# A graph-attention layer on one core: 32-bit transposes of the denominators' accumulators, weighed by VectorE, in place of matmuls with a joining matrix

**Profiler page.** One profiled execution on the slowest core, in us unless ns is written; L12 is line 12 of the kernel. 1 busy time (PEld: TensorE's weight loads), 2 busy tenths in 40 slices (PEclk: granted clock), 3 DMA queues, 4 the chain that ended last, 5 costly groups with the idle time before them and its releaser, 6 DMA issues.

```text
span 776.4 us, 14631 instructions
## 1 busy us (share of the span) xinstructions
PE 730.4 (94%) x5892; PEld 342.4 (44%) x5892; DVE 726.5 (94%) x1281; ACT 678.6 (87%) x437; POOL 46.7 (6%) x55
## 2 busy tenths in 40 slices
PE   2766998899999999999999999999999999999996
PEld 2632333354445544454444544454445544544444
DVE  4899999899999999999999999999999999999964
ACT  2899999698999799998999899989999899979601
POOL 2100000000000003000000003000020003000100
PEclk9998999999999999999999999999999999999997
DMA  9979999899999999999999999999999999998100
GB/s 249 421 309 373 379 390 387 350 367 344 390 408 420 405 385 406 409 420 374 389 410 420 404 386 404 412 420 383 368 410 422 408 383 397 421 419 314 29 1 16
DMA packets 46869, 279.47 MB, mean 360 GB/s; under 512 B 12048, under 2 KB 12176, under 8 KB 14032
## 3 DMA queue, kind: packets, MB, share of 16 engines
q1 hardware_dynamic: 44448, 270.84, 88.1%
q0 software_dynamic: 2208, 7.60, 2.6%
q10 hardware_dynamic: 144, 0.07, 0.0%
HBM read 276.33 MB, written 2.16 MB: 359 GB/s over the span
## 4 chain that ended last, share of the span: by engine, by line
PE 79%; DMA 1%; ACT 1%; issue 1%; DVE 1%; ACTq 0%; POOLq 0%; DVEq 0%
PE bank L1005 52%; PE bank L1016 13%; PE bank L930 7%; PE bank L1030 4%; PE bank L940 2%; PE bank L1032 1%; DMA rows<-sd_rows 1%; ACT signs L405 1%; PE bank L1080 0%; DVE feat L680 0%; ACT below L471 0%; PE bank L1073 0%; DVE below L689 0%; ACT bits L418 0%; ACT packs L412 0%
## 5 line engine op out<-in xcount | busy, mean ns | idle before, releaser
L405 ACT ACTIVATE signs<-ring,sc 128x4096 fp8e4<-128x4096 int32 x128 | 474.8, 3709 | 0.0
L1005 PE MATMUL bank<-masks,feat 128*128 128x512 fp8e4 x2048 | 470.1, 384 | 2.0 <-issue 2.0
L1005 PEld LDWEIGHTS bank<-masks,feat 128*128 128x128 f16 x2048 | 191.9, 99 | 272.5 <-issue 64.0
L689 DVE TENSOR_SCALAR below<-rows,neg_d 128x1024 uint8<-128x1024 f32 x416 | 280.0, 749 | 3.7 <-DMA rows<-sd_rows 0.4
L716 DVE SCALAR_TENSOR_TENSOR masks<-nibbles,below 128x512 int32<-128x512 int32 x256 | 159.6, 686 | 4.2 <-ACT below L471 3.1
L722 DVE SCALAR_TENSOR_TENSOR masks<-nibbles,masks 128x512 int32<-128x512 int32 x256 | 159.5, 687 | 0.0
L1016 PE MATMUL bank<-masks,den_w 128*2 128x512 fp8e4 x2048 | 122.0, 380 | 0.0
L471 ACT ACTIVATE below<-rows,sd 128x1024 int8<-128x1024 f32 x96 | 106.7, 1149 | 6.6 <-DMA rows<-sd_rows 6.6
L930 PE MATMUL bank<-signs,weigh 128*32 128x512 fp8e4 x1024 | 68.3, 384 | 10.6 <-ACT signs L405 7.8
L412 ACT ACTIVATE packs<-bank,sc 128x512 uint16<-128x512 f32 x64 | 43.8, 684 | 34.5 <-PE bank L930 34.2
L1016 PEld LDWEIGHTS bank<-masks,den_w 128*2 128x2 f16 x2048 | 42.8, 83 | 52.7 <-issue 1.1
(11 more groups left out here) (141 smaller groups left out, 259.0 us busy)
## 6 DMA issues: line engine op xcount, KB each, us to landing
ring<-in_adj SPq DMA_DIRECT2D x128, 2048.0 KB, 12.6
rows<-sd_rows POOLq DMA_DIRECT2D x7, 512.0 KB, 11.1
feat<-in_x SPq DMA_DIRECT2D x4, 512.0 KB, 5.4
big<-in_x POOLq DMA_DIRECT2D x8, 256.0 KB, 11.7
out_x<-big POOLq DMA_DIRECT2D x7, 256.0 KB, 7.7
out_x<-big SPq DMA_DIRECT2D x2, 128.0 KB, 2.8
sd_rows<-sdT ACTq DMA_DIRECT2D x1, 64.0 KB, 7.0
w<-in_L_gnn_W SPq DMA_DIRECT2D x2, 16.0 KB, 3.1
```

What stands on the lines that cost most here:

```text
L405: nc.scalar.activation(signs_p[:, s % 2], slots[:, s], ACT.Sign, bias=minus_half, saturate=False).then_inc(signed, 1)
L689: ins = nc.vector.tensor_scalar(below8[:, below0(c) + t, :], s_rows[:, n], neg_d[:, j:j + 1], 120.0, ALU.is_le, ALU.mult)
L1005: ins = nc.tensor.matmul(acc[k][h][:, :], feats[:, k, tile_of(c, t), :], masks8[:, h, k, t, :], start=(c == 0 and t == 0), stop=(c == NC - ...
```

**Old kernel.**

| what | value |
|---|---|
| time, median of 3 runs | 774.28 us (773.52 to 776.19) |
| profiled execution: time, span | 778.17 us, 776.4 us |
| TensorE busy over the span | 730.4 us (94%) |
| VectorE busy over the span | 726.5 us (94%) |
| ScalarE busy over the span | 678.6 us (87%) |
| TensorE busy from 200 to 700 us | 100.00 of each 100 us |
| VectorE busy from 200 to 700 us | 97.00 to 98.28 of each 100 us |
| ScalarE busy from 200 to 700 us | 92.11 to 95.49 of each 100 us |
| granted TensorE clock from 200 to 757 us | 1.00 |

**Task.**

```python
h = jnp.maximum(_layernorm(x, axis=-1), 0.0)          # x: 8192 x 64
Wh = h @ W                                            # W: 64 x 64
e = (Wh @ a[:64, 0])[:, None] + (Wh @ a[64:, 0])[None, :]
e = jnp.where(e > 0, e, 0.2 * e)
scores = jnp.where(adj > 0, e, -9e15)                 # adj: 8192 x 8192, int32
out = x + jax.nn.elu(jax.nn.softmax(scores, axis=1) @ Wh)
```

**Change tried.** The joining matmul of each 128 columns of `den_sb` (two columns out, summed over the four pairs of rows by the matrix `merge_den`) is replaced by a 32-bit transpose, 128 columns out. `round_pe` comes after it as before. In `end_round` the four transposes stand behind all eight `merge` matmuls rather than between them. VectorE multiplies eight values of each transposed tile (two masks, two places, high and low) with a factor in `row_d`, which now has a high and a low column, and adds the eight with one reduction.

```diff
-            make(nc.gpsimd.tensor_tensor(den_k[:, 0:2, :], parts[:, :, 0, 0:2], parts[:, :, 1, 0:2], ALU.add))
-            make(nc.gpsimd.tensor_scalar(merge_den[:, :], den_k[:, 0:2, 1], 1 / LO, 0.0, ALU.mult, ALU.add))
-            nc.gpsimd.tensor_tensor(merge_den[:, :], merge_den[:, :], den_k[:, 0:2, 0], ALU.add)\
-                .then_inc(merge_ready, 1)
...
+                def den_weighed(h, tiles):
+                    parts = den[h][:, :].rearrange("p (t k u m) -> p t k u m", t=HT, k=2, u=2)
+                    return nc.vector.tensor_tensor(den_k[:, :, :].rearrange("p t (k u m) -> p t k u m", k=2, u=2),
+                                                   parts[:, :, :, :, 0:2],
+                                                   row_d[:, tiles, :, :].unsqueeze(3)
+                                                   .to_broadcast([P, HT, 2, 2, 2]), ALU.mult)
+                def den_total():
+                    return nc.vector.tensor_reduce(den_row[:, :], den_k[:, :, :], AX.X, ALU.add)
...
-                    parts = den[h][:, 0:2 * HT].rearrange("p (t k) -> p t k", k=2)
-                    tie(nc.vector.tensor_tensor(den_k[:, :, :], parts, row_d[:, tiles, :], ALU.mult), 1)
-                    tie(nc.vector.tensor_tensor(den_row[:, :], den_k[:, :, 0], den_k[:, :, 1], ALU.add), 2)
+                    tie(den_weighed(h, tiles), 1)
+                    tie(den_total(), 2)
...
-                link(nc.vector.tensor_scalar(row_d[:, :, :], row_f[:, :, :], sc[:, 6:7], VTOP / DTOP,
-                                             ALU.mult, ALU.mult))
+                for m in range(2):
+                    link(nc.vector.tensor_scalar(row_d[:, :, :, m], row_f[:, :, :], sc[:, 6:7],
+                                                 VTOP / DTOP / (1.0, LO)[m], ALU.mult, ALU.mult))
...
-                        last = nc.tensor.matmul(den[h][:, 2 * t:2 * t + 2], den_sb[:, cols], merge_den[:, :],
-                                                start=True, stop=True)
+                    for t in range(HT):
+                        cols = slice(h * HB + t * P, h * HB + (t + 1) * P)
+                        last = nc.tensor.transpose(den[h][:, bass.ts(t, P)], den_sb[:, cols], ident[:, :])
```

More of the change, by code:

```diff
@@ L133, in gat_preln_program @@
         merge = sb("merge", [P, F])
-        merge_den = sb("merge_den", [P, 2])
         mean_wh = sb("mean_wh", [P, F])
@@ L149, in gat_preln_program @@
         row_f = sb("row_f", [P, T, 2])
-        row_d = sb("row_d", [P, T, 2])
-        den_k = sb("den_k", [P, HT, 2])
+        row_d = sb("row_d", [P, T, 2, 2])
+        den_k = sb("den_k", [P, HT, 8])
         den_row = sb("den_row", [P, HT])
@@ L336, in _ @@
             nc.gpsimd.tensor_tensor(merge[:, :], merge[:, :], ident[:, 0:F], ALU.add).then_inc(merge_ready, 1)
-            parts = ident[:, :].rearrange("p (k u c) -> p k u c", k=2, u=2)
-            make(nc.gpsimd.tensor_tensor(den_k[:, 0:2, :], parts[:, :, 0, 0:2], parts[:, :, 1, 0:2], ALU.add))
-            make(nc.gpsimd.tensor_scalar(merge_den[:, :], den_k[:, 0:2, 1], 1 / LO, 0.0, ALU.mult, ALU.add))
-            nc.gpsimd.tensor_tensor(merge_den[:, :], merge_den[:, :], den_k[:, 0:2, 0], ALU.add)\
-                .then_inc(merge_ready, 1)
             for g in range(XG // 2, XG):
@@ L853, in _ @@
                 v.wait_ge(round_pe, b * 2 + 2)
-                parts = den[1][:, 0:2 * HT].rearrange("p (t k) -> p t k", k=2)
-                fine(nc.vector.tensor_tensor(den_k[:, :, :], parts, row_d[:, tiles, :], ALU.mult))
-                fine(nc.vector.tensor_tensor(den_row[:, :], den_k[:, :, 0], den_k[:, :, 1], ALU.add))
+                fine(den_weighed(1, tiles))
+                fine(den_total())
                 fine(nc.vector.tensor_scalar(no_edge[:, 1, :], den_row[:, :], 0.0, None, ALU.is_equal))
@@ L1072, in last_granule @@
                     for t in range(HT):
-                        last = nc.tensor.matmul(den[1][:, 2 * t:2 * t + 2],
-                                                den_sb[:, HB + t * P:HB + (t + 1) * P], merge_den[:, :],
-                                                start=True, stop=True)
+                        last = nc.tensor.transpose(den[1][:, bass.ts(t, P)],
+                                                   den_sb[:, HB + t * P:HB + (t + 1) * P], ident[:, :])
                     last.then_inc(round_pe, 1)
@@ L1108, in _ @@
                 pe.wait_ge(den_zero, 2)
-                pe.wait_ge(merge_ready, 2)
+                pe.wait_ge(merge_ready, 1)
                 for i in range(GR):
```

**Predicted.** The prediction took TensorE to bound the kernel where the change acts, as long as VectorE keeps up. Seven blocks' 4.9 us plus 0.7 us at the last block made 5.6 us, so 768.7 us, range 766.3 to 772.8 us.

**Effect.** The edit saved 0.96% of the run time.

| what | before | after |
|---|---|---|
| time, median | 774.7 us (772.1 to 777.31, 6 runs) | 766.7 us (766.02 to 767.68, 6 runs) |
| ratio, 95% interval | | 0.9904 (0.9882 to 0.9926), that is 7.4 us (5.7 to 9.1) |
| profiled execution: time, span | 778.17 us, 776.4 us | 766.86 us, 765.2 us |
| TensorE, VectorE busy over the span | 730.4, 726.5 us | 717.8, 726.9 us |

The medians are 8.0 us apart; the ratio makes it 7.4 us. The two profiled spans lie 11.2 us apart. Of this, 1.8 us are there before the first block has ended (the first `end_round` begins at 157.44 us before and at 155.65 us after; the clock was low in other moments of the start). This is not shown to be an effect of the change: in the eight traces of this case that moment lies between 154.29 and 157.44 us, at 154.40 and 157.44 us in two kernels that differ in nothing up to there.

The account below looks back on a forecast made before the run.

Parts of the forecast that it names:

- Four transposes in place of eight instructions, 0.44 us off each half: At each half's end on TensorE, four transposes at 0.11 us replace eight joining instructions; 7.0 us over 16 halves, an upper bound.
- VectorE takes back a part, 0.7 of 0.88 us a block remaining: VectorE's two wider steps cost 0.05 to 0.1 us more per half, so 0.7 of TensorE's 0.88 us a block is gained.
- Seven blocks, 4.9 us: Gain over seven blocks, at 0.7 us a block: 4.9 us.
- The last block, 0.7 us: At the last block both ends of a half lie on the chain that ends last; gain 0.7 us.
- The sum: Seven blocks' 4.9 us plus the last block's 0.7 us: 5.6 us gained, so 768.7 us.
- The way to a slower kernel, transposes 0.24 us apart: Four transposes take 0.97 us, not 0.87, and VectorE's steps add about as much: 777 us; chance of slower 0.05.

**Why the prediction was right, and where its terms were off.**

The forecast was 768.7 us in a range of 766.3 to 772.8 us; measured were 766.7 us, close to the fast end of the range. The main cause of the gain is TensorE's time: some 4.7 of about 7.4 us. Before the change TensorE alone set the pace of a block: with about 1 us of VectorE's work taken out of each block, the kernel before kept its period of 86.43 us. The change replaces eight joining instructions by four transposes at the end of each half, 2.72 us becoming 2.33 us, and the period fell to 85.86 us. With the change in blocks 1 to 7 alone the kernel ran at 768.92 us, 5.3 us (3.3 to 7.3) under the kernel before. A second part comes from the last block: with the change there alone it ran at 771.8 us, 3.5 us (2.2 to 4.8) faster. The two add up to 8.8 us rather than 7.4. Both seem to have had the fall of the clock in the last block less often than the kernel before, so that part may be counted twice; their intervals leave room for chance too.

- **Four transposes in place of eight instructions, 0.44 us off each half.** Right in kind: the two instructions of each 32-bit matmul here stand 0.11 us apart, with 2 or with 64 columns, and a 32-bit transpose is one such instruction. Measured were 0.39 us: four transposes took 0.55 us to the start of the next matmul, not 0.44 us, with 0.13, 0.10 and 0.11 us between their starts and 0.21 us behind the start of the last. With the last joins widened from 2 to 128 columns, the stretch took 0.08 us more in all, so columns cost next to nothing here. The Trainium skill, page "TensorE: Matmul & The Clock Gate", Part 4, gives about 275 ns for a transpose of 128x128 within a kernel, for 16-bit data; the transposes of 32 bits show the same mean of 275 ns here, though their starts are only 0.10 to 0.13 us apart.
- **VectorE takes back a part, 0.7 of 0.88 us a block remaining.** Right in kind; 0.57 us remained, of 0.78 us. The wider steps were put at 0.05 to 0.1 us a half and took 0.045 us. Of the 0.21 us lost, 0.10 us are these steps: with them narrow again and the transposes kept, blocks went from 85.75 to 85.64 us, which is TensorE's own time. The other 0.11 us in the mean come from three blocks of six, 85.98 us long, in which VectorE started 0.23 us late after its own work: with the steps that add the mean rows cut from 512 to 8 columns all blocks took 85.75 us. The prediction looked for the loss in VectorE's load as a whole. The runs show it on one path: the transposes of the first half release VectorE, VectorE works through the ends of both halves, and TensorE's `sums` wait until it has freed their bank. On this path 45 ns more on VectorE, twice a block, come back in full, although VectorE was idle for over 1 us of each 100.
- **Seven blocks, 4.9 us.** Measured 3.42 us in six blocks and 0.36 us in the seventh stretch, 3.8 us.
- **The last block, 0.7 us.** This is the term that was mis-sized. The removed instructions gave 0.95 us at full clock. But in the profiled execution before the change the granted clock was 0.50 from 760.5 to 766 us, at the end of the joins and behind them, so that the next 16 matmuls took 5.91 us in place of 3.62 us, and the stretch before them 762.28 - 756.83 = 5.45 us in place of 4.41 us: 3.3 us in all. After the change the clock stayed at 1.00 until TensorE's work was done. The trace before the change already has the low clock, but the prediction put what the change could give back of it at nothing, without a reason.
- **The sum.** 3.8 + 0.95 us is 4.7 us. The rest is the clock. Its price differs from one execution to another: in the two traces that show the fall it cost TensorE 3.3 and 1.7 us. Of 13 executions of the kernel before, eleven took 775.4 us in the median and two 771.9 us in the mean. Adding up the stretches that the traces show, an execution without the fall would end by about 773.2 us and one with it at 773.7 us or later (an estimate). So the eleven, all over 774.2 us, are probably those in which the clock fell; then the fall is worth 3.5 us, and 3.5 x 11 / 13 = 3.0 us on average: 7.7 us in all, where 7.4 us (5.7 to 9.1) were measured. That the forecast of 5.6 us was close is partly luck: two errors, 1.1 us too much for the blocks and about 3 us too little for the end, partly cancelled.
- **The way to a slower kernel, transposes 0.24 us apart,** did not come: four took 0.55 us, where that would have been 0.97 us. The group of eight at the start of the kernel that took 1.94 us, under the same granted clock of 1.00, does not show what transposes cost in the middle of dense work; why it was slow is open.

What stays open is why the clock falls behind the joining matmuls in most executions and not in all. With the joining matmuls kept in the last block but not in the others it held in the profiled execution, and by the times in three of four; with the last joins widened to 128 columns the kernel was 1.3 us faster, with an interval that just reaches no difference (ratio 0.9967 to 1.0). Also open is the last store: from the end of VectorE's last step to the end of the span 4.2 us passed before the change and 2.6 us after, with stores of the same size. It took 4.2 and 4.6 us in the two traces in which the clock fell behind the joins, 2.5 to 2.6 us in five of the other six and 3.5 us in one. So it seems to go with the fall and to make it dearer, but no run tells why.

**What to carry to other kernels.**

Count a 32-bit matmul with few columns by its instructions: two, 0.11 us apart here, whether 2 or 128 columns wide. A 32-bit transpose is one, so it can replace a small joining matmul if another engine adds the parts. Before counting on another engine's spare time, follow the loop between the two: idle time elsewhere does not pay for steps that lie in it. And look at the granted clock in the windows of the kernel's end: here it fell behind a stretch of small 32-bit matmuls in most executions, and putting transposes in their place was worth 3.5 us rather than their own 0.95 us.

**What the runs showed of the hardware that was not expected.**

- The granted clock fell to 0.50 after 3.2 us of 32-bit joins in one execution and after 4.3 us in another, although TensorE shows as 100% busy in them.
- Widening the moving side of 32-bit matmuls from 2 to 128 columns cost 0.08 us for 16 instructions, each of which has a weight load of 128x128 beside it.
- VectorE's reduction of 128x32 to 128x4 took 186 ns and its addition of 128x4 164 ns, its multiplication 185 ns for 128x32 and 162 ns for 128x8: four times the elements or more cost 22 or 23 ns at this size.
